# Second edge pass of a graph network: rows of a whole slot by one-hot matmuls, twelve gathers for the other three

### Which function is being tuned?

```python
msg = jnp.concatenate([x[src], edge_reg_embedding], axis=1)      # 128 + 32 features
h = leaky_relu(msg @ W1.T, negative_slope=0.01)                  # 80 features per edge
summed = segment_sum(h, dst, num_segments=n_nodes)
mean_nbr = summed / maximum(deg, 1.0)[:, None]
out = leaky_relu(concatenate([x, mean_nbr], axis=1) @ W2.T + b2, negative_slope=0.01)
```

### Which lines change?

All four tiles of slot 2 get their rows by one-hot matmuls (`PK` 1 to 0, so `PT` 3 to 4), and GpSimd issues 12 gathers per turn. Each one-hot is 512 columns wide instead of 384, each window has four matmuls instead of three, and the quarters of a turn have 6, 6, 6 and 7 windows instead of 7, 6, 6 and 6. The last seven windows' one-hots move to another buffer, the fourth tile's rows gather in one more PSUM bank, and both reads of the sums are now two tiles wide.

```diff
--- before.py
+++ after.py
@@ -56,11 +56,11 @@
 STEPS = {1: (8, 1), 2: (13, 8), 3: (12, 6), 4: (13, 0)}
 AHEAD = 2
 PB = 2
-PK = 1
+PK = 0
 PT = T - PK
 PIECES = 3 * HID
 MID = N // 2
-PQ = (0, 7, 13, 19, NW)
+PQ = (0, 6, 12, 18, NW)
 ADDS_AFTER = {3: ((3, 6, 12), (2, 5)), 4: ((2, 6, 9, 12, 13), ())}
 
 
@@ -166,7 +166,13 @@
         keyhot = carve(late, P, 0, 2 * T * (KEYS + 1), BF16).rearrange("p (a k n) -> p a k n", a=2, k=T)
         lohot = carve(late, P, 2 * T * (KEYS + 1) * 2, 2 * T * (SB + 1), BF16).rearrange("p (a k n) -> p a k n", a=2, k=T)
 
-        srchot = carve(late, WIN, 0, NW * PT * P, BF16).rearrange("p (w t e) -> p w t e", w=NW, t=PT)
+        srchot = [carve(buf, WIN, at, n * PT * P, BF16).rearrange("p (w t e) -> p w t e", w=n, t=PT)
+                  for buf, at, n in ((late, 0, PQ[3]), (turns, SLOTS * T * R * 4, NW - PQ[3]))]
+
+        def hot_of(w):
+
+            return srchot[0][:, w, :, :] if w < PQ[3] else srchot[1][:, w - PQ[3], :, :]
+
         yleft = carve(accb, WIN, NW * PIECES * 2, CH * HID, F32).rearrange("p (j f) -> p j f", j=CH)
 
         xrdhot = carve(late, P, 2 * T * (KEYS + 1) * 2 + 2 * T * (SB + 1) * 2, T * RD, BF16).rearrange("p (k n) -> p k n", k=T)
@@ -201,7 +207,7 @@
 
         banks = ps("banks", [P, 8, 512])
         p0, p1, p2, p3 = [banks[:, 2 * n:2 * n + 2, :] for n in range(4)]
-        picked = [t[:, 0:PIECES] for t in (p0[:, 0, :], p0[:, 1, :], p3[:, 0, :])]
+        picked = [t[:, 0:PIECES] for t in (p0[:, 0, :], p0[:, 1, :], p3[:, 0, :], p3[:, 1, :])]
         def flat(t):
             return t[:, :, :].rearrange("p a n -> p (a n)")
 
@@ -907,7 +913,7 @@
                     pe.wait_ge(s_shot, s * NW + PQ[q + 1])
                     for w in range(PQ[q], PQ[q + 1]):
                         for t in range(PT):
-                            last = pe.matmul(picked[t], srchot[:, w, t, :], ypieces[:, w, :],
+                            last = pe.matmul(picked[t], hot_of(w)[:, t, :], ypieces[:, w, :],
                                              start=(w == 0), stop=(w == NW - 1))
                     last.then_inc(s_picked, 1)
 
@@ -1409,7 +1415,8 @@
                     dve.wait_ge(s_par[1], i * SLOTS + (b + 1))
                     onehots(par, parg[:, b, 2, :], s_hot[1])
 
-                    dve.wait_ge(s_rows[1][b], i * (16 * by_pool(1, b)) + 16 * by_pool(1, b))
+                    if by_pool(1, b):
+                        dve.wait_ge(s_rows[1][b], i * (16 * T) + 16 * T)
                     dve.wait_ge(s_q, i * SLOTS + (b + 1))
                     if b == PB:
                         dve.wait_ge(s_pread, i * 2 + 3)
@@ -1424,18 +1431,16 @@
 
                     dve.wait_ge(s_srow, s + 1)
                     for w in range(PQ[q], PQ[q + 1]):
-                        dve.tensor_scalar(srchot[:, w, :, :], srow[:, :, :], nodes[:, w:w + 1], None,
+                        dve.tensor_scalar(hot_of(w), srow[:, :, :], nodes[:, w:w + 1], None,
                                           ALU.is_equal).then_inc(s_shot, 1)
 
                 def read_picked(i):
 
                     dve.wait_ge(s_picked, i * 4 + 4)
-                    dve.tensor_reduce(rows[:, PB, PK:PK + 2, 0:HID],
-                                      p0[:, :, 0:PIECES].rearrange("p t (m f) -> p t f m", m=3), X, ALU.add
-                                      ).then_inc(s_pread, 1)
-                    dve.tensor_reduce(rows[:, PB, PK + 2, 0:HID],
-                                      p3[:, 0, 0:PIECES].rearrange("p (m f) -> p f m", m=3), X, ALU.add
-                                      ).then_inc(s_pread, 1)
+                    for t, bank in ((0, p0), (2, p3)):
+                        dve.tensor_reduce(rows[:, PB, t:t + 2, 0:HID],
+                                          bank[:, :, 0:PIECES].rearrange("p t (m f) -> p t f m", m=3), X, ALU.add
+                                          ).then_inc(s_pread, 1)
 
                 def pick_ahead(i, b, more):
```

### What does the profiler show before the change?

How to read it: one execution, slowest core, us unless ns; L and a number is a source line. 1 busy time by engine, 2 the same in 40 slices (tenths; PEclk the granted TensorE clock), 3 DMA queues, 4 the chain that set the end, 5 groups by cost and what they waited for, 6 DMA issues and landing times.

```text
span 2309.8 us, 48075 instructions
## 1 busy us (share of the span) xinstructions
PE 1676.1 (73%) x12015; PEld 1341.7 (58%) x12016; DVE 1473.2 (64%) x3941; ACT 947.7 (41%) x2267; POOL 1477.0 (64%) x1502
## 2 busy tenths in 40 slices
PE   3677676666666666666888888888888885298597
PEld 2555554445554445545667676777767675176486
DVE  8555555555555555556677777777777777745557
ACT  6555555555555555552122222222222222364162
POOL 6777777777777777764777777777777771310011
PEclk9888888888888898886898989898999995599798
DMA  5222222222222222221333333333333320000000
GB/s 184 77 78 77 77 78 77 77 76 77 77 78 77 77 75 78 77 72 26 63 63 65 62 64 62 65 61 65 61 66 62 66 57 9 23 6 11 12 6 22
DMA packets 205273, 143.54 MB, mean 62 GB/s; under 512 B 129765, under 2 KB 181129, under 8 KB 205115
## 3 DMA queue, kind: packets, MB, share of 16 engines
q0 software_dynamic: 58016, 103.25, 18.6%
q1 hardware_dynamic: 146683, 38.33, 7.4%
q10 hardware_dynamic: 544, 1.61, 0.2%
HBM read 134.82 MB, written 8.25 MB: 62 GB/s over the span
## 4 chain that ended last, share of the span: by engine, by line
POOL 34%; issue 28%; PE 13%; DVE 13%; DMA 6%; ACT 4%; DVEq 1%; POOLq 0%; ACTq 0%; PEldq 0%; PEld 0%; SPq 0%
POOL early L452 20%; POOL turns L452 13%; PE banks L962 6%; DMA turns<-table_msg,idx 3%; DMA early<-table_x,idx 3%; DVE late L1427 2%; PE banks L819 2%; PE banks L910 2%; ACT turns L575 2%; DVE shared L1416 1%; PE banks L1022 1%; DVE turns L1433 1%; DVE shared L1230 1%; DVE shared L1219 0%; DVE shared L1218 0%
## 5 line engine op out<-in xcount | busy, mean ns | idle before, releaser
L452 POOL DMA_INDIRECT early<-table_x,idx x784 | 765.0, 976 | 249.1 <-issue 234.1
L452 POOL DMA_INDIRECT turns<-table_msg,idx x637 | 618.3, 971 | 196.9 <-issue 188.9
L910 PE MATMUL banks<-acc,late 125*128 125x240 bf16 x3675 | 461.2, 286 | 124.2 <-DVE turns L1436 109.0
L910 PEld LDWEIGHTS banks<-acc,late 125*128 125x128 bf16 x3675 | 376.3, 106 | 168.3 <-DVE late L1427 73.3
L819 PE MATMUL banks<-turns,early 128*128 128x200 bf16 x2352 | 283.7, 280 | 261.9 <-DMA early<-table_x,idx 261.9
L819 PEld LDWEIGHTS banks<-turns,early 128*128 128x128 bf16 x2352 | 223.1, 109 | 325.1 <-DMA early<-table_x,idx 317.7
L811 PE MATMUL banks<-late 128*125 128x500 bf16 x784 | 309.2, 472 | 55.8 <-issue 31.9
L1427 DVE TENSOR_SCALAR late<-srow,nodes 125x384 bf16<-125x384 f16 x1225 | 318.3, 328 | 47.5 <-issue 46.0
L1322 DVE TENSOR_TENSOR counts<-counts,banks 125x625 f32 x196 | 157.8, 805 | 287.9 <-PE banks L819 284.2
L1302 DVE TENSOR_SCALAR late<-iota,turns 128x626 bf16<-128x626 f16 x784 | 262.6, 399 | 116.2 <-issue 63.9
L534 ACT ACTIVATE idx<-indices 128x4 int32 (+1 forms) x392 | 77.2, 197 | 554.7 <-DVEq L1475 552.3
(11 more groups left out here) (176 smaller groups left out, 2019.2 us busy)
## 6 DMA issues: line engine op xcount, KB each, us to landing
early<-table_x,idx POOLq DMA_INDIRECT x784
turns<-in_ea_t SPq DMA_DIRECT2D x196, 64.0 KB
turns<-in_src SPq DMA_DIRECT2D x49, 224.0 KB
turns<-table_msg,idx POOLq DMA_INDIRECT x637
table_x<-late SPq DMA_DIRECT2D x5, 420.0 KB
x<-in_x_windows SPq DMA_DIRECT2D x5, 320.0 KB, 7.0
acc<-in_x_t SPq DMA_DIRECT2D x1, 1562.5 KB, 8.6
table_att<-shared SPq DMA_DIRECT2D x5, 288.8 KB
```

Of the source, the lines that this page charges most:

```text
L452: pool.indirect_dma_start(rows[:, b, k, 0:TABW[l]] if l > 0 else xrows[:, b, k, :, :].rearrange("p m f -> p (m f)"), None, tables[l].ap(), ...
L910: last = pe.matmul(picked[t], srchot[:, w, t, :], ypieces[:, w, :], start=(w == 0), stop=(w == NW - 1))
```

### How long did it take before?

| what | before |
|---|---|
| median of 3 runs | 2313.27 us (2310.77 to 2317.02) |
| the profiled execution | 2311.63 us |
| its span in the profile | 2309.8 us |
| busy, share of the span | PE 73%, DVE 64%, POOL 64%, ACT 41% |
| second pass, 1500 to 1600 us, busy in 100 us | PE 82.88, DVE 73.65, POOL 75.90, ACT 23.42 us |
| gathers of the second pass in the whole span | 637 (13 in each of 49 turns) |
| one-hots and picks in the whole span | 1225 on DVE, 3675 matmuls on PE |

### What happened to the run time?

The edit saved 2.3% of the run time.

| | before | changed |
|---|---|---|
| median | 2312.02 us (4 runs, 2309.24 to 2317.02) | 2258.10 us (4 runs, 2255.86 to 2261.14) |
| ratio, 95% interval | | 0.9765 (0.9744 to 0.9786) |
| span of the profiled execution | 2309.8 us | 2254.0 us |

The four runs of the kernel before are the three of "Time and profile before" and one more. The change saves 53.9 us, 2.3%. The lines of the changed kernel that answer to the earlier trace rows follow, groups by line from 1200 to 1860 us (busy us, mean ns | idle before, releaser). The releaser is what ended the idle time; "issue" means that the profile shows nothing that was waited for. L1434 are the one-hots, L916 the picks.

What follows compares the result with a forecast made beforehand. The prediction took GpSimd's gathers to bound the second pass, the bound then passing to VectorE with TensorE close behind. Sum: 2313 - 36 + 3 = 2280 us, 8 times in 10 between 2256 and 2318 us.

Steps and rivals of the forecast that it cites:

- That GpSimd's gathers bound the pass: Second pass: GpSimd issues 13 gathers back to back, one in 1.27 us, which make a turn of 16.55 us.
- one less is worth at most 62 us: GpSimd, second pass: twelve gathers need 15.3 us, 1.27 us less in each of 49 turns, if nothing else fills the gap.
- That the bound would pass to VectorE at about 15.8 us a turn: Second pass: VectorE's loop becomes 15.6 to 16.2 us, TensorE close behind; 0.75 us times 48 saves 36 us.
- the wider one-hot: VectorE: 512 columns instead of 384 take about 0.07 us more, at most 0.087; 25 add 1.7 to 2.2 us a turn.
- The loop of 13.7 us that VectorE and TensorE needed before: One turn before, between additions of fetched rows: 15.51 us, of which 1.79 us is a wait for a gather.
- 0.25 us for the wider read: VectorE's loop: the wider second read of the sums adds about 0.25 us.
- That TensorE would need 3.1 us more and be full at 15.3 us: TensorE, each turn: 25 more matmuls at 0.126 us, added to 12.2 us busy at full clock.
- The way to the slower side: TensorE's idle stretch before the read stays, clock about 0.55 for 3 us a turn; about 2337 us; slower by over 0.3%: 0.13.
- The start, 3 us: First turn: its one-hots and picks, which nothing overlaps, give back about 3 us.

### Why was the prediction right, and which step was off?

The main cause of the measured 53.9 us is one gather less per turn on GpSimd. Its gathers follow one another at 1.27 to 1.28 us, 13 of them made a turn of 16.54 us and 12 make one of 15.37 us; 1.17 us in 48 turns is 56.3 us. Leaving the gather out of the kernel before, with nothing in its place, gave a turn of 15.38 us and 2253.6 us; putting a useless thirteenth gather back into the changed kernel gave 16.53 us and 2311.4 us.

The measured 2258.1 us lies 2 us inside the fast end of the stated range, 2256 to 2318 us. The direction and the engine that bounds the pass were forecast rightly; a saving of 33 us was forecast and 53.9 us was measured, so it is the width of the range, and not the sum, that holds the result.

- **That GpSimd's gathers bound the pass, and that one less is worth at most 62 us.** Right, as both runs show. 56.3 us of the 62 us were realised in the turns.
- **That the bound would pass to VectorE at about 15.8 us a turn, so that only 36 us are left.** This step failed; it is why 2280 us was forecast and 2258.1 us measured. The gathers still set the turn, at 15.37 us. The term that was mis-sized is the wider one-hot (VectorE's comparison that makes the matrix by which TensorE picks rows): 384 columns took 0.26 us, and 0.07 to 0.087 us were allowed for 128 more. In the changed kernel 512 columns took (234.9 + 90.3)/(762 + 301) = 0.306 us, 0.047 us more, so 25 of them add 1.16 us and not 1.7 to 2.2 us. The step from 384 to 512 columns alone gives, by proportion, an estimate of 0.14 us for the first 384 columns and 0.12 us that any one-hot costs. The Trainium skill, "VectorE: DVE Perf Modes", in the section "The TRN2 errata — SBUF-src ops pay a fixed extra latency per instruction", states that VectorE instructions that read SBUF run slower than their specification by a fixed cost per instruction, which weighs less the larger the operand. The two durations agree with that: a third more columns took 18% more time.
- **The loop of 13.7 us that VectorE and TensorE needed before, and 0.25 us for the wider read.** The read grew from 0.95 to 1.21 us, as forecast. 13.7 + 1.16 + 0.26 is 15.1 us, and with only eleven gathers a turn, where they no longer bind, the turn was 15.17 us. The loop's length is thus confirmed, but not its make-up. The 13.7 us were read from one early turn, which held another 0.17 us of waiting for a gather at 1125.88 us, and with eleven gathers it was TensorE's 14.8 us of work and its 0.36 us of waiting for the read that filled the turn.
- **That TensorE would need 3.1 us more and be full at 15.3 us.** Too much: it was busy 498.24/600 of 16.54 us, 13.7 us a turn, and is busy 576.62/600 of 15.37 us, 14.8 us. The 0.126 us taken for a pick (one matmul of a one-hot) was a mean over two clocks and was added to 12.2 us read at full clock. With the clock at 1.00 a pick is 0.109 us: 25 more are 2.7 us, and 12.2 + 2.7 is 14.9 us. All 100 picks cost 10.9 us where 75 cost 9.4 us.
- **The way to the slower side, in which TensorE's standstill ahead of the read and with it the half clock stay, and a turn takes 17.0 us.** It didn't come about. The standstill, in which TensorE waits until VectorE has read the picked sums, fell from 2.24 to 0.60 us a turn and the clock stayed at 1.00. It took both halves of the change: the gather alone left out gave 1.94 us, the wider picks alone (with the useless gather) 1.32 us. VectorE's wait for gathers fell from 1.95 us a turn (82.5 us in 700) to 0.38 us (16.2 us in 660), but each half alone had 1.2 us of that wait a turn and the standstills differed, so they go back to the wait only in part. And where most of the standstill stayed, with the gather alone left out, it didn't lengthen the turn: 15.38 us.
- **The start, 3 us.** The first read of picked sums comes 3.4 us later, of which 1.2 us lie ahead of the pass and 2.2 us in its first turn. 2.9 us return behind the last read, which had not been counted.

Both bounds that stood against the gain, 15.1 us of VectorE with TensorE and 14.8 us of TensorE's busy time, lie under the 15.37 us of twelve gathers, so nearly the whole gather came out as gain. The margin is thin: leaving out one more gather, with no picks in its place, gave only 9.5 us in the turns (12.5 us by the medians, most of the rest ahead of the pass).

### What carries over to other kernels?

Where work is moved off a bound engine, set its new total beside the loops that receive it, each priced at the size that it will have; scaling a short instruction by its width charges the fixed part again, and a mean over two clocks overcharges TensorE. A standstill that lies inside the time that another engine sets is not to be added to the new turn, even where it stays. Two small runs settle such a case: the removed item alone left out, and the removed item put back alone.

### What did the runs show of the hardware?

The longer TensorE paused in a turn until VectorE had read the picked sums, on average from 1200 to 1800 us, the lower was its mean granted clock. With 2.24 us of pause in the kernel before it was 0.91, with 1.99 us and only the quarters of the picks cut into 6, 6, 6 and 7 windows instead of 7, 6, 6 and 6 it was 0.93, with 1.94 us and the gather left out 0.94, with 1.32 us and the useless gather added 0.97, and with 0.60 us in the changed kernel 1.00. Of the two levels, 1.2 and 2.4 GHz, the lower one came behind the pause and not in it, as in this turn before, in which the pause ended at 1510.74 us and the clock was at half in the rows from 1512 to 1515 us (the third number from the end is the clock):

```profile
1508.40:1510.74 2.34, 0.01 (x1) 0.00 (x1) 2.34 (x10) 0.00 (x0) 1.73 (x3) 1.00 0.53 100
1511.00:1512.00 1.00, 1.00 (x12) 0.92 (x10) 0.78 (x4) 0.00 (x0) 0.69 (x2) 0.90 0.74 118
1512.00:1513.00 1.00, 1.00 (x7) 0.76 (x6) 1.00 (x4) 0.99 (x3) 0.84 (x1) 0.50 0.49 99
1514.00:1515.00 1.00, 1.00 (x3) 0.55 (x3) 0.00 (x0) 0.00 (x0) 0.69 (x2) 0.50 0.11 20
```

The Trainium skill, "TensorE: Matmul & The Clock Gate", in the section "What's actually happening", states that the array's clock is throttled by how busy it has been of late. The traces agree, with 2.24 us of pause at 0.91 and 0.60 us at 1.00.

33% more picks raised TensorE's busy time by only 1.0 us a turn, from 13.7 to 14.8 us, where 25 picks at 0.109 us are 2.7 us; by this estimate the higher clock paid for 1.7 us.
